# Attention maxima: two tiles at a time, their matmuls alternated between the halves of TensorE's rows

### Which function is being tuned?

```python
x = x + 0.5 * ffn(layernorm(x))      # 1024 x 512, weights 4-bit
x = x + attention(layernorm(x))      # the part around the change
x = x + 0.5 * ffn(layernorm(x))

# attention: 32 heads of 16 columns, 1024 positions
qkv = hidden @ qkv_w + qkv_b         # q and k are then turned by rope
scores = einsum('bqhd,bkhd->bhqk', q, k) * scale
scores = scores + (1.0 - causal) * MASK_VAL
probs = softmax(scores)              # needs the maximum of each row
ctx = einsum('bhqk,bkhd->bqhd', probs, v)
return ctx @ out_w + out_b
```

### Which lines change?

Two consecutive maxima tiles (which have the same shape and opposite row halves) become one block on TensorE: it waits for both side banks, then issues the score matmuls of both tiles head by head, alternating the halves, and the masks likewise. The plans deal in such pairs, in the projection (4, 2, 4, 2, 4 and then 2 tiles instead of 3 each time, 2 and 1) and in the groups. In the first group's fourth step, six tiles of the next group stand around the turn of the second half's maxima. The norm's sum moves from bank 2 to bank 3.

```diff
--- before.py
+++ after.py
@@ -378,10 +378,11 @@
         QKV_LOW = len([item for item in QKV_PLAN if item[0] != "norm"])
         QKV_PLAN += [("qk", 8), ("qk", 9), ("v", 4), ("qk", 10)]
         leading = [("max", 0, n) for n in range(NMAX)]
+        LEAD_PAIRS = [0, 2, 3, 5, 6, 8]
         for i in range(5):
-            QKV_PLAN += [("qk", 11 + i)] + leading[3 * i:3 * i + 3]
+            QKV_PLAN += [("qk", 11 + i)] + leading[2 * LEAD_PAIRS[i]:2 * LEAD_PAIRS[i + 1]]
         LED = 18
-        QKV_PLAN += [("v", 5), ("max_rows", 0, 0)] + leading[15:17] + [("v", 6)] + leading[17:LED] + [("v", 7)]
+        QKV_PLAN += [("v", 5), ("max_rows", 0, 0)] + leading[16:LED] + [("v", 6), ("v", 7)]
 
         def group_plan(g):
 
@@ -395,31 +396,38 @@
             for n in range(NPV):
                 side = []
                 if late and n < HT - 1:
-                    side += late[n * len(late) // (HT - 1):(n + 1) * len(late) // (HT - 1)]
+                    pairs = len(late) // 2
+                    a, b = 2 * (-(-n * pairs // (HT - 1))), 2 * (-(-(n + 1) * pairs // (HT - 1)))
+                    side += [late[i:i + 2] for i in range(a, b, 2)]
                 while k < len(work) and (sum(cost[:k]) * sum(columns) < sum(cost) * sum(columns[:n + 1])):
-                    side.append(work[k])
-                    k += 1
+                    side.append(work[k:k + 2])
+                    k += 2
                     if k == NMAX_LOW + 6:
-                        side.append(("max_rows", g + 1, 0))
-                if n == (0 if g > 0 else HT - 1):
-                    side.insert(1, ("max_rows", g, 1))
+                        side.append([("max_rows", g + 1, 0)])
+                if g == 0 and n == HT - 1:
+                    side += [work[i:i + 2] for i in range(k, 6, 2)]
+                    k = max(k, 6)
+                    side.insert(2, [("max_rows", g, 1)])
+                if g > 0 and n == 0:
+                    side.insert(1, [("max_rows", g, 1)])
                 if n == 1 and g > 0:
-                    side.insert(1, ("turn_ctx", g - 1, 1))
+                    side.insert(1, [("turn_ctx", g - 1, 1)])
                 if n == HT + 2:
-                    side.insert(1, ("turn_ctx", g, 0))
+                    side.insert(1, [("turn_ctx", g, 0)])
                 if g == GROUPS - 1 and n in (NPV - 4, NPV - 3):
-                    side.append(("out_turn", g, n - NPV + 4))
+                    side.append([("out_turn", g, n - NPV + 4)])
                 if g == GROUPS - 1 and n == NPV - 1:
-                    side.append(("out_proj", g, 0))
+                    side.append([("out_proj", g, 0)])
                 a, b = -(-len(side) // 3), -(-2 * len(side) // 3)
-                plan += [("score", g, n, 0)] + side[:a] + [("score", g, n, 1)] + side[a:b]
+                parts = [[item for block in part for item in block] for part in (side[:a], side[a:b], side[b:])]
+                plan += [("score", g, n, 0)] + parts[0] + [("score", g, n, 1)] + parts[1]
                 if n > 0:
                     plan.append(("pv", g, n - 1))
                 elif g > 0:
                     plan += [("pv", g - 1, NPV - 1), ("take_ctx", g - 1, 1)]
                 if n == HT:
                     plan.append(("take_ctx", g, 0))
-                plan += side[b:]
+                plan += parts[2]
             return plan
 
         ATTEND = [item for g in range(GROUPS) for item in group_plan(g)]
@@ -1256,7 +1264,7 @@
                 add_tile(1, 1, t)
                 if t == 0:
                     dve.wait_ge(squares_summed, 1)
-                    dve.tensor_reduce(norm_squared[:, 0:1], ps[:, 2, 0:KT + 1], AX.X, ALU.add).then_inc(norm_taken, 1)
+                    dve.tensor_reduce(norm_squared[:, 0:1], ps[:, 3, 0:KT + 1], AX.X, ALU.add).then_inc(norm_taken, 1)
                 dve.wait_ge(x_updated, ST - t)
                 dve.bn_stats(stats[:, st, :], xres[:, st, :]).then_inc(norm_stats, 1)
                 dve.wait_ge(norm_stats, 2 * ST - t)
@@ -1510,7 +1518,7 @@
                 if last:
                     kind, n = last[-1]
                     pe.wait_ge(qk_biased if kind == "qk" else v_taken, n + 1)
-                elif bank == 2:
+                elif bank == 3:
                     pe.wait_ge(norm_taken, 1)
                 elif bank >= 4:
                     pe.wait_ge(x_updated, ST)
@@ -1551,34 +1559,45 @@
                     kind, n = [other for other in QKV_PLAN if other[0] in ("qk", "v") and qkv_slot(other)[1] == bank][-1]
                     pe.wait_ge(qk_biased if kind == "qk" else v_taken, n + 1)
 
-            def score_max(g, n):
-
-                item = ("max", g, n)
-                st, c, width, heads = MAX_TILES[n]
-                bank = side_bank(item)
+            def score_max_pair(g, n):
+
                 if n == 0 and g == 0:
                     pe.wait_ge(first_stack_low, 16 * 12)
                     pe.wait_ge(rows_copied, 16 * 8)
                     pe.wait_ge(const_set, 5)
                 if n == (NMAX_LOW if g == 0 else 0):
                     pe.wait_ge(stack_loaded[g % 3], 16 * (12 * (g // 3 + 1) + 2))
-                wait_side_bank(item)
+                tiles = [(*MAX_TILES[n + b], side_bank(("max", g, n + b))) for b in range(2)]
+                for b in range(2):
+                    wait_side_bank(("max", g, n + b))
+                st, c, width = tiles[0][:3]
                 diagonal = c + width == (st + 1) * P
-                for h, j in enumerate(heads):
-                    jj, a = j % 2, j // 2
-                    rows = slice(jj * SLOT, jj * SLOT + KA)
-                    half_rows = slice(jj * SLOT, jj * SLOT + SLOT)
+                for h in range(len(tiles[0][3])):
                     end = (h + 1) * width
-                    ins = pe.matmul(ps[:, bank, end - width:end], stack_q[g % 3][rows, a, st * P:(st + 1) * P],
-                                    stack_k[g % 3][rows, a, c:c + width], start=True, stop=not diagonal,
-                                    tile_position=(jj * SLOT, 0))
-                    if diagonal:
+                    last = h == len(tiles[0][3]) - 1
+                    for _, _, _, heads, bank in tiles:
+                        jj, a = heads[h] % 2, heads[h] // 2
+                        rows = slice(jj * SLOT, jj * SLOT + KA)
+                        ins = pe.matmul(ps[:, bank, end - width:end], stack_q[g % 3][rows, a, st * P:(st + 1) * P],
+                                        stack_k[g % 3][rows, a, c:c + width], start=True, stop=not diagonal,
+                                        tile_position=(jj * SLOT, 0))
+                        if last and not diagonal:
+                            ins.then_inc(side_ready, 1)
+                    if not diagonal:
+                        continue
+                    for _, _, _, heads, bank in tiles:
+                        jj = heads[h] % 2
+                        half_rows = slice(jj * SLOT, jj * SLOT + SLOT)
                         pe.matmul(ps[:, bank, end - P:end], ident_rows[half_rows, 0, :], mask_rows[half_rows, 0, :],
                                   start=False, stop=False, tile_position=(jj * SLOT, 0))
+                    for _, _, _, heads, bank in tiles:
+                        jj = heads[h] % 2
+                        half_rows = slice(jj * SLOT, jj * SLOT + SLOT)
                         ins = pe.matmul(ps[:, bank, end - SLOT:end], ident_rows[half_rows, 1, :],
                                         mask_rows[half_rows, 1, SLOT:P], start=False, stop=True,
                                         tile_position=(jj * SLOT, 0))
-                ins.then_inc(side_ready, 1)
+                        if last:
+                            ins.then_inc(side_ready, 1)
 
             def turn_max_rows(g, half):
 
@@ -1594,7 +1613,7 @@
             pe.wait_ge(raw_split, KT)
             pe.wait_ge(squared, KT + 1)
             pe.wait_ge(const_set, 7)
-            pe.matmul(ps[:, 2, 0:KT + 1], all_ones[:, :], squares[:, :], start=True, stop=True).then_inc(squares_summed, 1)
+            pe.matmul(ps[:, 3, 0:KT + 1], all_ones[:, :], squares[:, :], start=True, stop=True).then_inc(squares_summed, 1)
             for kind, *at_item in QKV_PLAN:
                 if kind == "qk":
                     project_qk(at_item[0])
@@ -1602,14 +1621,14 @@
                     project_v(at_item[0])
                 if kind == "norm":
                     norm_turn(ST + at_item[0])
-                if kind == "max":
-                    score_max(*at_item)
+                if kind == "max" and at_item[1] % 2 == 0:
+                    score_max_pair(*at_item)
                 if kind == "max_rows":
                     turn_max_rows(*at_item)
 
             for kind, g, *rest in ATTEND:
-                if kind == "max":
-                    score_max(g, rest[0])
+                if kind == "max" and rest[0] % 2 == 0:
+                    score_max_pair(g, rest[0])
```

### Where does the old version spend its time?

One profiled execution on the slowest core, in us unless ns is written; L12 is line 12 of the kernel. 1 busy time (PEld: TensorE's weight loads), 2 busy tenths in 40 slices (PEclk: granted clock), 3 DMA queues, 4 the chain that ended last, 5 costly groups with the idle time before them and its releaser, 6 DMA issues.

```text
span 891.2 us, 13288 instructions
## 1 busy us (share of the span) xinstructions
PE 821.2 (92%) x4876; PEld 582.3 (65%) x4876; DVE 538.9 (60%) x871; ACT 444.6 (50%) x585; POOL 343.6 (39%) x392
## 2 busy tenths in 40 slices
PE   0799998999989999898999999998899999999998
PEld 0578777877868778543443444432688888888886
DVE  5787888787635787965888888882471111112222
ACT  6876778776615332324687787879221111111110
POOL 5787888879931175610344453222110000000000
PEclk9899999999999999966999999999999999999999
DMA  7334334343438121313101110000202222224555
GB/s 193 125 141 140 144 142 165 149 160 119 189 131 301 47 71 54 102 37 96 29 11 37 38 38 23 16 3 1 95 1 95 95 95 98 96 100 151 200 198 195
DMA packets 38538, 91.85 MB, mean 103 GB/s; under 512 B 12478, under 2 KB 21438, under 8 KB 31308
## 3 DMA queue, kind: packets, MB, share of 16 engines
q1 hardware_dynamic: 38460, 91.01, 30.1%
q10 hardware_dynamic: 16, 0.01, 0.0%
HBM read 62.29 MB, written 28.45 MB: 102 GB/s over the span
## 4 chain that ended last, share of the span: by engine, by line
PE 61%; DVE 17%; ACT 8%; issue 7%; POOL 6%; DMA 1%; SPq 0%; DVEq 0%; POOLq 0%; ACTq 0%
PE ps L1417 7%; PE ps L1418 7%; PE ps L1419 7%; PE ps L1649 6%; DVE maxima L1244 6%; PE ps L1572 5%; PE ps L1437 4%; PE ps L1439 4%; PE ps L1438 4%; PE ps L1631 3%; ACT lines L891 3%; DVE ps L1100 2%; DVE ps L1096 2%; POOL w_scaled L715 2%; ACT probs L1022 1%
## 5 line engine op out<-in xcount | busy, mean ns | idle before, releaser
L1244 DVE TENSOR_REDUCE maxima<-ps 128x1 f32<-128x512 f32 (+3 forms) x320 | 183.3, 630 | 33.1 <-PE ps L1578 24.3
L1022 ACT ACTIVATE probs<-ps,qk_unscale 128x1024 f32<-128x1024 f32 (+1 forms) x192 | 164.5, 898 | 67.9 <-PE ps L1631 66.2
L1417 PE MATMUL ps<-xT_hi,wT 128*128 128x512 f32 x448 | 179.2, 400 | 9.7 <-DVE wT L1108 7.4
L1418 PE MATMUL ps<-xT_hi,wT 128*128 128x512 f32 x448 | 177.0, 395 | 0.0
L1419 PE MATMUL ps<-xT_lo,wT 128*128 128x512 f32 x448 | 177.0, 395 | 0.0
L1115 DVE TENSOR_TENSOR hid<-silu_g,ps 128x512 f32<-128x512 f32 (+1 forms) x56 | 38.3, 685 | 132.2 <-PE ps L1419 131.5
L1572 PE MATMUL ps<-stack_k,stack_q 48*128 48x512 f16 (+3 forms) x384 | 106.3, 344 | 6.2 <-DVE maxima L1244 4.7
L845 POOL TENSOR_SCALAR_AFFINE_SELECT probs<-probs 128x256 f32<-128x256 f32 x128 | 52.2, 409 | 153.3 <-ACT probs L1022 153.3
L1417 PEld LDWEIGHTS ps<-xT_hi,wT 128*128 128x128 f32 x448 | 85.7, 191 | 29.6 <-DVE wT L1108 10.1
L1419 PEld LDWEIGHTS ps<-xT_lo,wT 128*128 128x128 f32 x448 | 85.7, 191 | 18.4
L904 ACT ACTIVATE silu_g<-ps 128x512 f32<-128x512 f32 x56 | 33.0, 592 | 129.3 <-PE ps L1419 129.2
(11 more groups left out here) (138 smaller groups left out, 1376.0 us busy)
## 6 DMA issues: line engine op xcount, KB each, us to landing
wT<-weights_split SPq DMA_DIRECT2D x35, 1024.0 KB, 4.8
weights_split<-wT SPq DMA_DIRECT2D x21, 1024.0 KB, 3.9
codes<-in_L_ffn_gate_q SPq DMA_DIRECT2D x14, 256.0 KB, 3.0
codes<-in_L_ffn_up_q SPq DMA_DIRECT2D x14, 256.0 KB, 3.3
codes<-in_L_ffn_down_q SPq DMA_DIRECT2D x14, 256.0 KB, 3.0
raw_w<-in_L_attn_qkv_w SPq DMA_DIRECT2D x4, 768.0 KB, 6.0
stack_q<-qk_rows SPq DMA_DIRECT2D x42, 64.0 KB
stack_k<-qk_rows SPq DMA_DIRECT2D x42, 64.0 KB
```

Source lines behind the costliest of these rows:

```text
L1022: act.activation(probs[step % 3][pair][:, :, c:HALF], ps[:, 2 * pair:2 * pair + 2, c:HALF], ACT.Exp, scale=qk_unscale[:, 1:2]).then_inc(ex ...
L1244: dve.tensor_reduce(maxima[:, c // BANK, st, heads[0]:heads[-1] + 1:2], ps[:, side_bank(item), 0:len(heads) * width].rearrange("p (j n) -> ...
L1417: pe.matmul(bank, w[0], xT_hi[:, kt, cols], start=kt == 0, stop=False)
L1418: pe.matmul(bank, w[1], xT_hi[:, kt, cols], start=False, stop=False)
```

### What were the times without the change?

| | |
|---|---|
| median of 3 runs | 892.52 us (888.47 to 892.65) |
| profiled execution's own time, and its span | 892.93 us, 891.2 us |
| PE busy | 821.2 us (92%) |
| DVE busy | 538.9 us (60%) |
| ACT busy | 444.6 us (50%) |
| L1244 DVE TENSOR_REDUCE maxima<-ps | x320, 183.3 us busy, mean 630 ns, idle before 33.1 |
| L1572 PE MATMUL ps<-stack_k,stack_q (maxima) | x384, 106.3 us busy, mean 344 ns |
| L1631 PE MATMUL ps<-stack_q,stack_k (scores) | x384, 79.6 us busy, mean 337 ns |
| L1649 PE MATMUL ps<-probs,v_ext (pv) | x768, 84.9 us busy, mean 515 ns |
| PEclk, 40 slices of 22.3 us | 9899999999999999966999999999999999999999 |

### What did the forecast say?

The prediction took TensorE as the tighter limit of the repeating groups, VectorE close behind. About 1.5 us kept in each of seven groups, 10.5 us, and nothing in the projection: 892.5 - 10.5 = 882 us, 80% range 873 to 891.

### What happened to the run time?

The edit cost 7.1% of the run time.

| | before | after |
|---|---|---|
| median | 892.59 us (4 runs, 888.47 to 896.09) | 956.05 us (4 runs, 953.63 to 958.18) |
| ratio after / before | | 1.0712, 95% interval 1.0656 to 1.0768 |
| span of the profiled execution | 891.2 us | 952.4 us |
| mean granted clock | 0.975 | 0.941 |

What follows compares the result with a forecast made beforehand.

Steps and rivals of the forecast that it cites:

- the new order of the tiles: Two maxima tiles' matmuls reordered so neighbours use opposite row halves; no matmul or reduction removed, no separate cost booked.
- the tighter limit, with VectorE close behind: In 30 us of the repeating groups TensorE is busy 28.2 us, VectorE 25.96; VectorE's floor is 24.1 us a group.
- VectorE's 24.1 us of waiting for tiles: VectorE's waits for maxima tiles, 24.1 us in seven groups, are all that can go from the maxima lines.
- The joint wait: A pair needs two of three side banks, so TensorE starts it one reduction, 0.63 us, later than a lone tile.
- 1.5 us kept of 3.7: About 1.5 us gained in each of seven groups, 10.5 us in all, after part returns as waiting.
- The saving of 3.7 us of TensorE's time in a group: Diagonal score and mask matmuls of a group take 7.3 us in a row, about 3.7 us in pairs.
- Nothing in the projection: No gain counted in the projection, because VectorE is already 98% busy there.
- The way named to a longer time: Short TensorE gaps bring half clock in later groups: 10 us per stretch, gain partly kept, 897 us; slower given 0.11.

### Why was the prediction wrong?

The prediction was 882 us, 10.5 us faster, within 873 to 891; measured were 956.05 us against 892.59, 7.1% slower.

- **The main cause: the new order of the tiles, which the forecast put at nothing without a reason.** Kept with tiles one at a time, neither paired nor waiting for two banks, the order alone took 949.59 us, 55.6 us over the kernel before measured beside it; half-clock stretches of 10.2 us in most groups are part of that. The largest single part found in it is GpSimd's. GpSimd follows the same plan as TensorE: the tile that ends a half's maxima now stands between the two score pairs of an earlier step, so GpSimd waits for VectorE's reduction and negates the maxima before it masks the probabilities of the second score pair, and TensorE's probabilities-times-v matmuls wait behind that. With only the negations put back behind the masks the changed kernel took 931.38 us, 24.7 us less, and a group 30.30 us instead of 34.17. The prediction named no work of GpSimd and never asked where the negations would land. The Trainium skill, Perfetto Trace Analysis, section Tensor Engine Instruction (MATMUL, LD_WEIGHTS), says that GpSimd, unlike TensorE with its limited reordering, is a strict first-in, first-out engine; this trace agrees: the mask whose exponential had ended at 500.85 us starts at 502.14 us, behind the negation.
- **The rest of the order.** With the negations behind the masks and tiles one at a time it took 917.36 us against 892.52. Of these 24.8 us, 11.1 lie in the projection: attention's first exponential starts at 398.9 us instead of 387.8. Before the change the tiles of the third and fourth of a group's 12 steps stood singly, one behind each score pair; now two stand ahead of the second score pair and none behind it, and a group's last step has none.
- **TensorE as "the tighter limit, with VectorE close behind".** Busy shares of 94% and 87% were read as if shorter work on TensorE made the group shorter. The two engines hand tiles to each other through three side banks, and that hand-over is sensitive: the kernel before, with nothing added but that the first tile of a pair also waits for the second's bank, took 943.49 us against 893.95. The forecast took VectorE's 24.1 us of waiting for tiles as spread over seven groups; 9.2 us of it lie between 380 and 420 us, in the first group. After the change such waits are 45.7 us (385 to 640 us).
- **The joint wait: a pair starts one reduction later, "and part of the 3.7 us comes back as waiting".** The mechanism was right and the size was not. With 1.5 us kept of 3.7, about 2.2 us a group were booked for the joint wait; added to the old order it makes a group 31.42 us instead of 27.85, 3.6 us, and it costs 49.5 us in all, more than half of it ahead of the steady groups. Pairing as a whole, joint wait and overlap of the two halves together, cost 14.0 us where the negations stood behind the masks (931.38 against 917.36 us) and 6.5 us where they stood in front (956.05 against 949.59).
- **The saving of 3.7 us of TensorE's time in a group.** The overlap is there and the size was too large: at full clock TensorE was busy for 23.93 us of a group with pairs and 26.67 with single tiles in the same order, 2.7 us less. It was worth 12.0 us where the joint wait was already paid: the new order with the joint wait but no interleaving took 968.08 us. The step from "TensorE is shorter" to "the group is shorter than before" failed. The Trainium skill, TensorEngine Tiling (Array Packing), section PSUM Bottleneck, says that tiling speeds up TensorE but not the emptying of PSUM. The trace agrees: 320 reductions of 633 ns remain, 630 before.
- **"Nothing in the projection".** Nothing was gained there, but time was lost: with the projection's plan and single tiles put back the changed kernel took 941.35 us, 14.7 us less, and attention's first exponential came 12.0 us earlier. Pairing is not what did it, as with single tiles in the new plan the first exponential was late too (400.3 us instead of 387.8). Four tiles in a row on three banks go with 13.6 us in which TensorE waits for reductions that stand behind VectorE's rope work (turning q and k).
- **The clock.** The way named to a longer time, half clock in later groups (897 us), did come, once in each steady group for 3.4 us, but it followed from the waits: with the negations put back the dips of the steady groups went (the granted clock from 507 to 511 us is 1.00 instead of 0.57) and the sixth step of a group took 2.47 instead of 3.73 us. By that step it made some 1.3 of the 6.3 us that a group lost.

What stays open: the parts overlap (order 55.6 us alone, joint wait 49.5 us alone, 74.1 us together, and 63 us with the interleaving), so only what each one gives back is known. The 8.8 us lost in the first group, where the granted clock is 0.61 instead of 0.72, were not divided, and neither were the 1.4 us by which a group of the new order exceeds the old (29.23 to 27.85) with single tiles and the negations behind the masks. What the six tiles around the first group's second turn do was not tried alone.

### What carries over to other kernels?

Where several engines walk one plan, a new order for one engine's sake has to be read through the lists of all the others: look for an instruction that waits for something late and now stands ahead of ones that are ready. Making a block of two out of single tiles on a ring of three buffers takes away a buffer of slack, and it is better judged by who waits for the ring (here TensorE's 1.1 us from 480 to 600 us before, 21.7 after) than by how much shorter the block is. If two engines stand near 90% and feed each other, time saved on one is not yet time saved: here 2.7 us less work on TensorE in a group came with a group 1.07 us longer.

```profile
PE ps L1572 <- DVE maxima L1244: 1.1, 5, 0.2
```

### What did the runs show of the hardware?

The granted clock turned small waits into larger ones. In the steady groups the changed kernel ran 3.4 us of each 34.17 us group at half clock (1.2 of 2.4 GHz), and there a pv step that takes 0.99 us in the chain took 1.86:

```profile
507.76 1.86 PE ps L1668 x8
...
511.76 0.99 PE ps L1668 x8
```

With the negations put back, TensorE's waits for the masks from 480 to 600 us fell from 9.9 to 1.4 us, and from 490 to 600 us the granted clock was 1.00, with TensorE busy for 86.20 of 110 us; in the kernel before it was 1.00 with 103.68 us busy. With the new order and the joint wait but no interleaving TensorE was busy for 87.59 us of the same stretch, and the granted clock was 0.81.

A pair of matmuls in opposite halves, 512 columns each, is listed as 0.39 us for both, the same as one alone.
